# The splitting of the expert weights moved to GpSimd

### What does this kernel compute?

```python
# differential attention (77 context rows)
qp = (q @ Wq.T).reshape(b, t, 2, HD).transpose(0, 2, 1, 3) * SCALING
kp = k @ Wk.T
scores = softmax(einsum('bhtd,bsd->bhts', qp, kp))
attn_w = scores[:, 0] - lam * scores[:, 1]
attn = einsum('bts,bsd->btd', attn_w, v @ Wv.T)
attn = attn * rsqrt(mean(attn ** 2) + EPS) * (1.0 - LAMBDA_INIT)
x = x + attn @ Wo.T
# then causal self-attention with 16 heads, and the experts, of which each token uses two
for e in range(NUM_EXPERTS):
    mid = gelu(flat @ exp_W1[e] + exp_b1[e])
    out = out + w_full[:, e:e + 1] * (mid @ exp_W2[e] + exp_b2[e])
```

### What was edited?

The four splits of a batch leave the programs of ScalarE and VectorE and go to GpSimd, which makes each in three instructions: it scales in place, copies to float16, and subtracts. SyncE's waits before the stores name GpSimd in place of VectorE. The noting of a batch's places comes behind the splits of the next batch in GpSimd's program.

```diff
@@ SyncE
-                            sp.wait_ge(*of("dve", "wlo", 0, w))
+                            sp.wait_ge(*of("pool", "wlo", 0, w))
...
-                    sp.wait_ge(*of("dve", "wlo", 1, w))
+                    sp.wait_ge(*of("pool", "wlo", 1, w))
@@ ScalarE
-            def expert_hi(i, w):
-
-                act.wait_ge(*of(f"ld_wexp{w}", i))
-                if i:
-                    act.wait_ge(*of(f"st_wexp{w}", i - 1))
-                elif led.batch:
-                    act.wait_ge(*of("pe", "B0", "ST", NG - 1, NT - 1, GH - 1, batch=led.batch - 1))
-                act.activation(w_split[:, w, 0], w_f32[:, w], ACT.Copy, scale=WS).then_inc(*did("act", "whi", i, w))
...
-                for w in range(2):
-                    expert_hi(0, w)
                 for h in range(2):
                     act.wait_ge(*of("pe", "A", "Q", h))
                     act.activation(q0[:, 0, h], slot("A", "Q", h), ACT.Copy, scale=float(P) ** -0.5 / WS).then_inc(*did("act", "A", "qhi", h))
-                for w in range(2):
-                    expert_hi(1, w)
@@ GpSimd
+            def split_expert(i, w):
+
+                pool.wait_ge(*of(f"ld_wexp{w}", i))
+                if i:
+                    pool.wait_ge(*of(f"st_wexp{w}", i - 1))
+                elif led.batch:
+                    pool.wait_ge(*of("pe", "B0", "ST", NG - 1, NT - 1, GH - 1, batch=led.batch - 1))
+                pool.tensor_scalar(w_f32[:, w], w_f32[:, w], WS, None, ALU.mult).then_inc(*did("pool", "wscaled", i, w))
+                pool.wait_ge(*of("pool", "wscaled", i, w))
+                pool.tensor_copy(w_split[:, w, 0], w_f32[:, w]).then_inc(*did("pool", "whi", i, w))
+                pool.wait_ge(*of("pool", "whi", i, w))
+                pool.tensor_tensor(w_split[:, w, 1], w_f32[:, w], w_split[:, w, 0], ALU.subtract).then_inc(*did("pool", "wlo", i, w))
...
             for b in range(NB):
                 led.phase, led.batch = 0, b
-                note_places(b)
+                for i in range(2):
+                    for w in range(2):
+                        split_expert(i, w)
+                if b:
+                    note_places(b - 1)
+            note_places(NB - 1)
@@ VectorE
-            def expert_lo(i, w):
-
-                dve.wait_ge(*of("act", "whi", i, w))
-                dve.scalar_tensor_tensor(w_split[:, w, 1], w_f32[:, w], WS, w_split[:, w, 0], ALU.mult, ALU.subtract).then_inc(*step("wlo", i, w))
...
-                for w in range(2):
-                    expert_lo(0, w)
                 for h in range(2):
                     dve.wait_ge(*of("act", "A", "qhi", h))
                     dve.scalar_tensor_tensor(q0[:, 1, h], slot("A", "Q", h), float(P) ** -0.5 / WS, q0[:, 0, h], ALU.mult,
                                              ALU.subtract).then_inc(*step("A", "qlo", h))
                     released(("A", "Q", h), "dve", ("A", "qlo", h))
-                for w in range(2):
-                    expert_lo(1, w)
```

More of the change, by code:

```diff
@@ L1682, in pool_end @@
                 batch_end(pool, "pool")
+            def split_expert(i, w):
[9 more added lines that the diff above has]
+                pool.tensor_tensor(w_split[:, w, 1], w_f32[:, w], w_split[:, w, 0], ALU.subtract).then_inc(*did("pool", "wlo", i, w))
             def note_places(b):
+                now, led.batch = led.batch, b
                 pool.wait_ge(*of("dve", "RT", "entry", batch=b))
@@ L1690, in note_places @@
                                                 entry[:, t, i], None).then_inc(*did("st_tab", b, t, i))
+                led.batch = now
             for b in range(NB):
                 led.phase, led.batch = 0, b
-                note_places(b)
+                for i in range(2):
[4 more added lines that the diff above has]
+            note_places(NB - 1)
             pool.wait_ge(*of("st_tab", NB - 1, NT - 1, 1))
```

### Where does the old version spend its time?

One profiled execution on the slowest core, in us unless ns is written; L12 is line 12 of the kernel. 1 busy time (PEld: TensorE's weight loads), 2 busy tenths in 40 slices (PEclk: granted clock), 3 DMA queues, 4 the chain that ended last, 5 costly groups with the idle time before them and its releaser, 6 DMA issues.

```text
span 4542.2 us, 49101 instructions
## 1 busy us (share of the span) xinstructions
PE 3383.8 (74%) x18770; PEld 1780.0 (39%) x18770; DVE 2298.7 (51%) x4977; ACT 1486.1 (33%) x2106; POOL 390.4 (9%) x298
## 2 busy tenths in 40 slices
PE   5278678678678669999568697585976877867869
PEld 2133333333333346666335233352333443333524
DVE  8765466466466345555463443724436334364243
ACT  2134434434434323332242332333224332233222
POOL 6000001001001124444000000000000000000000
PEclk7678778768868789999779696685977768866879
DMA  3211311221221346554211302102120112111130
GB/s 128 88 44 16 108 48 16 101 54 16 99 57 16 60 128 144 140 140 118 62 24 24 60 1 48 33 1 37 47 48 12 22 27 57 33 25 24 24 59 10
DMA packets 203889, 249.43 MB, mean 55 GB/s; under 512 B 99984, under 2 KB 166178, under 8 KB 191780
## 3 DMA queue, kind: packets, MB, share of 16 engines
q1 hardware_dynamic: 183945, 222.06, 19.4%
q0 software_dynamic: 19712, 24.20, 3.3%
HBM read 167.53 MB, written 77.25 MB: 54 GB/s over the span
## 4 chain that ended last, share of the span: by engine, by line
PE 52%; DVE 26%; DMA 7%; ACT 7%; issue 5%; SPq 2%; POOL 1%; DVEq 0%; ACTq 0%; another core or an unknown queue 0%; POOLq 0%
PE ps L806 5%; PE ps L808 5%; PE ps L807 5%; PE ps L1323 5%; DVE max_parts L1973 4%; PE ps L986 3%; PE ps L1117 3%; PE ps L948 3%; PE ps L1180 3%; PE ps L1187 2%; PE ps L1109 2%; PE ps L969 2%; PE ps L1126 2%; DVE minus_max_context L2117 2%; DMA q_stack<-scr_q 1%
## 5 line engine op out<-in xcount | busy, mean ns | idle before, releaser
L1973 DVE TENSOR_REDUCE max_parts<-ps 128x1 f32<-128x512 f32 (+3 forms) x768 | 388.8, 550 | 222.3 <-PE ps L951 173.1
L1425 ACT ACTIVATE arena<-ps 128x256 f32<-128x256 f32 (+7 forms) x512 | 321.6, 650 | 482.3 <-PE ps L969 292.6
L948 PE MATMUL ps<-k_stack,q_stack 96*128 96x512 f16 (+3 forms) x768 | 273.0, 391 | 70.4 <-DMA k_stack<-scr_k 30.7
L1893 DVE CAST arena<-arena 128x512 f16<-128x512 f32 (+2 forms) x296 | 144.4, 488 | 325.6 <-ACT arena L1588 235.2
L1493 ACT ACTIVATE arena<-ps 77x1024 f32<-77x1024 f32 x192 | 189.8, 1017 | 310.3 <-PE ps L1109 310.1
L969 PE MATMUL ps<-q_stack,k_stack 98*128 98x512 f16 (+3 forms) x768 | 260.5, 387 | 36.9 <-ACT arena L1425 22.7
L2395 DVE TENSOR_REDUCE max_parts<-ps 128x1 f32<-128x512 f32 x256 | 169.8, 687 | 170.3 <-PE ps L1298 168.3
L1323 PE MATMUL ps<-arena 128*96 128x512 f32 x512 | 246.1, 592 | 1.7 <-ACT arena L1652 1.7
L1895 DVE TENSOR_TENSOR arena<-arena 128x512 f16<-128x512 f32 (+2 forms) x296 | 239.0, 807 | 10.2
L1588 ACT ACTIVATE arena<-ps,arena 128x512 f32<-128x512 f32 x184 | 126.4, 687 | 355.6 <-PE ps L808 355.6
L1652 ACT ACTIVATE arena<-ps 128x1024 f32<-128x1024 f32 x128 | 130.5, 1023 | 336.8 <-PE ps L1312 336.8
(11 more groups left out here) (427 smaller groups left out, 7209.0 us busy)
## 6 DMA issues: line engine op xcount, KB each, us to landing
arena<-scr_expert_weights SPq DMA_DIRECT2D x46, 1024.0 KB, 6.7
q_stack<-in_exp_W SPq DMA_DIRECT2D x16, 1024.0 KB, 10.9
scr_expert_weights<-k_stack SPq DMA_DIRECT2D x16, 1024.0 KB, 4.9
q_stack<-scr_q SPq DMA_DIRECT2D x120, 128.0 KB, 4.0
scr_q<-arena SPq DMA_DIRECT2D x48, 256.0 KB, 3.6
k_stack<-scr_q SPq DMA_DIRECT2D x72, 128.0 KB, 4.4
scr_q<-arena SPq DMA_DIRECT2D x16, 512.0 KB, 4.3
scr_k<-arena SPq DMA_DIRECT2D x16, 512.0 KB, 4.6
```

Of the source, the lines that this page charges most:

```text
L948: mm = pe.matmul(s[:, 0:n], QS[0:MROW, buf, j, t * P:(t + 1) * P], KS[0:MROW, buf, j, c * CH:c * CH + n], start=True, stop=not on_edge)
L1425: act.activation(PR[:, n % NP, kt * P:T], slot(L, "ST", g, kt, j)[:, kt * P:T], ACT.Exp).then_inc(*did("act", L, "exp", g, kt, j))
L1973: dve.tensor_reduce(mpart[:, j * NT + t, c:c + 1], slot(L, "S", g, t, j, c)[:, 0:n], AX, ALU.max).then_inc(*frees("dve", L, "S", g, t, j, c))
```

### What were the times without the change?

| | |
|---|---|
| median of 3 runs | 4538.9 us (4538.78 to 4570.58) |
| the profiled execution | 4544.02 us, span 4542.2 us |
| busy: PE / DVE / ACT / POOL | 74% / 51% / 33% / 9% |
| chain that ended last, by engine | PE 52%, DVE 26%, DMA 7%, ACT 7%, issue 5% |
| ScalarE's hi parts (L1407) | 16 of 1.90 us (128x2048 f16<-128x2048 f32) |
| VectorE's lo parts (L1906) | 16 of 2.29 us |
| load of a weight (1024 KB) | 10.9 us from issue to landing (median of 16) |
| store of a split weight (1024 KB) | 4.9 us from issue to landing (median of 16) |

### What happened to the run time?

The edit cost 1.3% of the run time.

| | before | after |
|---|---|---|
| median of 10 runs each | 4549.72 us (4514.98 to 4570.58) | 4612.55 us (4577.16 to 4622.75) |
| ratio after / before | | 1.013, 95% interval 1.0095 to 1.0165 |
| profiled execution, its span | 4544.02 us, 4542.2 us | 4607.55 us, 4605.8 us |

A forecast was written before the change was run, and what follows sets the result against it. It took each differential attention batch to be bound by the chain through the split of the experts, not by a busy engine. 4539 - 60 + 28 gave about 4507 us; it predicted 4505 us, range 4468 to 4552 us.

The forecast's parts named there:

- The splits on ScalarE and VectorE held the score loop back: Differential attention: without the splits, scores begin at about 549, taking 15 us out of each batch's chain, 60 us in all.
- GpSimd needs 13.2 us for a split: Differential attention: two one-input passes about 6.2 us, subtraction at most 7.0; four splits end at 593, 6 us to spare.
- VectorE's instructions take up to three times as long beside GpSimd's: Score loop and the normalisations behind it: contention with GpSimd loses 7 us per batch, 28 us in all.
- The kernel becomes slower if VectorE slows GpSimd to 25 us a split: Differential attention: four splits end at 640, stacks fill some 27 us later, kernel about 4645 us; 9% slower by over 1%.
- The price: Score loop and normalisations: contention between GpSimd and VectorE, estimated at 7 us lost per batch, 28 us in all.

### Why was the prediction wrong?

The forecast was 4505 us, with a range of 4468 to 4552; measured were 4612.55 us, 1.3% above the kernel before.

The main cause of the measured outcome: while GpSimd runs one of its long instructions, VectorE's small ones that need two inputs from SBUF, or that read SBUF as a tensor_scalar, stand still, nearly always until it ends. VectorE's score loop in the differential attention, five small instructions for each of eight token tiles, took 9.7 us in the second batch before the change and 41.7 us after it. Taking the splits out of ScalarE's and VectorE's programs let the loop start 16.7 us sooner there. With 0.8 us lost in the rest, the batch's stretch up to the self-attention's first store became 16.0 us longer, and the four such stretches together 63.6 us (14.1, 16.0, 16.9 and 16.6; the first from the issue of its first expert load, the others from the issue of the load of their tokens). The two profiled spans differ by 63.6 us as well (4605.8 - 4542.2). That both are the same to the tenth is chance: by the fourth batch's first store the kernel was 70.1 us late, and it made up 6.5 us of it later.

- *The splits on ScalarE and VectorE held the score loop back, and without them it starts about 15 us earlier in each batch.* Right. In the second batch the loop starts 23.6 us after the load of the context begins, in place of 40.3 us: 16.7 us. With the splits left out of three batches altogether, each of these became 15 to 16 us shorter than before the change.
- *GpSimd needs 13.2 us for a split and is done well ahead of the self-attention.* Right in the end, though not in its parts. It took 11.3 us: 4.06 us for the subtraction, estimated at no more than 7.0, 1.90 us for the cast and 5.37 us for the scaling, estimated at 3.1 each. In the second batch the last split ended at 599.7 us (estimated at 593), and the self-attention's first spill, the store before which the splits had to be done, came only at 650.5.
- *VectorE's instructions take up to three times as long beside GpSimd's, which costs 7 us per batch and 28 us in all.* This step failed, in its size and in its mechanism. The cost was 31.9 us in the second batch's loop alone, and in the whole kernel VectorE's busy time grew by some 124 us in instructions that the change doesn't touch. The price came from the 1.69 us that a 128x512 instruction took on the average in the preparation, three times its share of a long one. As a rate, that would make 0.9 us of an instruction of 0.3. But the mean hid a wait, which is nearly always as long as what is left of the neighbour's instruction, however short one's own is. A tensor_scalar of 0.27 us became 5.34 us, twenty times.
- *The kernel becomes slower if VectorE slows GpSimd to 25 us a split, for then the self-attention waits for the splits.* The kernel did become slower, but not in this way. GpSimd wasn't slowed, its splits were never waited for, and the loss was VectorE's.

The kernel before held the evidence. VectorE's timeline in the preparation, where GpSimd paused from 68.5 to 69.8 us:

```profile
65.89 1.48 DVE L1790 TENSOR_SCALAR arena<-arena 128x512 f16<-128x512 f32 x1
67.40 1.63 DVE L1791 SCALAR_TENSOR_TENSOR arena<-arena 128x512 f16<-128x512 f32 x1
68.95 0.41 DVE L1790 TENSOR_SCALAR arena<-arena 128x512 f16<-128x512 f32 x1
69.40 0.69 DVE L1791 SCALAR_TENSOR_TENSOR arena<-arena 128x512 f16<-128x512 f32 x1
70.01 1.79 DVE L1790 TENSOR_SCALAR arena<-arena 128x512 f16<-128x512 f32 x1
```

GpSimd's instructions there took 1.59, 1.44 and 1.74 us. The tensor_scalar took 0.41 us in the pause and 1.79 beside one of 1.74; the scalar_tensor_tensor, whose mean of 1.69 us was used for the price, took 0.69 in the pause. So the time goes with the length of GpSimd's instruction. By the prediction's own times, a loop that begins at 549 us beside splits that run until 593, most of these 44 us would have been waits, in place of 7 (an estimate). After the change ten instructions of the second batch's loop waited, for 1.0 to 5.1 us each.

That it is the wait for a whole instruction, and not the amount of GpSimd's work, was shown by cutting its instructions into eight pieces. GpSimd then worked 51 us longer in all, the loop fell from 41.7 to 13.9 us, and the kernel took 4510.55 us, 0.9947 of the kernel before. That it is GpSimd, and not the new order, was shown by putting similar work, which nobody waited for, beside the kernel before the change: 4698.65 us, 1.0328 of that kernel.

The Trainium skill, page "SBUF — State Buffer", section "Who interferes with whom", states this rule: VectorE in a 2-port mode takes a pair of ports that GpSimd also uses, whoever issues first has it for the whole instruction, and the other "fully blocks". It says that a VectorE instruction with two SBUF inputs contends with a GpSimd instruction that reads SBUF, and that one with at most one SBUF input outside those modes does not. The traces agree where a VectorE instruction of 0.27 us took 5.34 beside a GpSimd instruction of 5.36, and in nearly all other waits. They differ where a VectorE instruction with two inputs was let in 1.6 us before the end of GpSimd's scaling, and there the measurement decides. The same skill's page "GPSIMD Engine Reference", section "4.1 Engine selection", puts one-input work on GpSimd at "roughly line-rate". The cast agrees (1.90 us for 128x2048, as on ScalarE before the change), the scaling of the same size in float32 doesn't (5.37 us), and the measurement decides.

### What carries over to other kernels?

Work moved to GpSimd is not free because GpSimd is idle: beside a stretch with many small VectorE instructions, count one GpSimd instruction's length for each of them that reads two SBUF inputs, or one in tensor_scalar form, for as long as GpSimd has work. Put long GpSimd instructions where VectorE reads PSUM or is idle (a placement that no run here tried), or cut them short: 336 more instructions cost GpSimd 51 us, 0.15 us each, against waits of up to 5.1 us. And where two engines run side by side, read single durations against the neighbour's timeline, for a mean of waits looks like a slower rate.

### What did the runs show of the hardware?

Which VectorE instructions waited could be seen form by form. The normalisation in the first batch before the change, then VectorE's timeline and GpSimd's in the same batch after it:

```profile
192.71 2.67 DVE L1876 TENSOR_SCALAR arena<-h_tokens,ln_mean_var,ln_rstd 128x256 f32<-128x256 f32 x8
```

```profile
194.85 18.23 DVE L1883 TENSOR_SCALAR arena<-h_tokens,ln_mean_var,ln_rstd 128x256 f32<-128x256 f32 x8
...
213.23 1.21 DVE L1894 TENSOR_TENSOR x_channels_hi_lo<-ps,x_channels_hi_lo 128x1024 f16<-128x1024 f32 x1
...
230.73 3.60 DVE L1942 SCALAR_TENSOR_TENSOR arena<-arena,small_work 128x77 f32<-128x77 f32 x1
...
234.67 0.16 DVE L1938 TENSOR_TENSOR small_work<-small_work,lambda_work 128x1 f32<-128x1 f32 x1
234.86 1.16 DVE L1940 TENSOR_SCALAR arena<-arena,small_work 128x77 f32<-128x77 f32 x1
```

```profile
213.01 2.05 POOL L1680 CAST k_stack<-q_stack 128x2048 f16<-128x2048 f32 x1
...
230.61 5.36 POOL L1678 TENSOR_SCALAR q_stack<-q_stack 128x2048 f32<-128x2048 f32 x1
```

Eight tensor_scalar instructions of the normalisation took 18.23 us in place of 2.67. A tensor_tensor with one input in PSUM ran at its usual 1.2 us inside GpSimd's cast. Reductions of PSUM (0.30 us) and reciprocals (0.15 us) kept their times too.

One thing doesn't fit the plain rule. At 230.73 the wait ended at 234.33, 1.6 us before GpSimd's scaling did; a tensor_tensor then ran in 0.16 us beside the same scaling, and the tensor_scalar at 234.86 waited again, until the scaling ended. The run with the side work shows the same in its first scaling of every batch, here in the second (VectorE, then GpSimd):

```profile
607.87 2.50 DVE L1958 TENSOR_TENSOR small_work<-small_work,lambda_work 128x1 f32<-128x1 f32 x1
```

```profile
607.04 4.40 POOL L1690 TENSOR_SCALAR k_stack_context<-k_stack_context 98x1664 f32<-98x1664 f32 x1 [335.01 <-DVE small_work L1951]
```

The wait ended at 610.37, 1.1 us before the scaling did. In all these cases GpSimd runs a tensor_scalar and VectorE's instruction has two inputs in SBUF; VectorE's tensor_scalar waited to the end of GpSimd's each of the 30 times that the two met in the score loops of these two runs. With GpSimd's instructions in pieces it is common: beside the scaling's pieces, of which eight take 6.55 us, a tile of the loop took 1.63 us, the time of two pieces, although three of its instructions contend (the multiplications at 546.97 and 548.59 follow each other by 1.62 us). What lets VectorE in there wasn't tried.
